# Splitting expert weights in place, mixing from one difference, and writing out the routed blocks, in a new order of work

## The diff under test

- The high and low parts of the routed experts are written straight into `W`; the buffer in HBM, its stores and its loads are gone. Experts 0 to 4 are split in phase one, once the tiles under their place are done; experts 5 to 7 (twelve pieces) are split during the first six blocks of phase two, with `Ws` as the landing place of the raw pieces. TensorE waits at each routed block, on a register's value, for the pieces of its expert.
- Mixing: ScalarE wrote two scaled copies for each of k, v, r (and k, r in c) and VectorE added them. Now ScalarE writes one `h`, VectorE takes one difference `d` and forms each mix as `d * share + h_late`, in two instructions of 256 columns.
- The routed blocks of TensorE are written out instead of looped; VectorE's and ScalarE's first nine blocks are written out.
- The order of all engines' lists, the banks and the counts of matmuls of ones are new; more places can hold such matmuls.

```diff
-WARM = dict(t_turn={0: 26, 1: 8, 3: 11}, t_k={0: 6, 1: 7}, t_v={3: 9}, t_o={0: 3, 1: 2}, e_g0={6: 14}, down={0: 8})
+WARM = dict(t_turn={0: 24}, t_k={0: 7}, t_o={0: 6}, c_turn={0: 14}, c_cr={0: 7, 1: 8}, d_turn={0: 11}, d_yT={7: 12}, e_u3={6: 7, 7: 5}, down={0: 9, 1: 8, 2: 9})
...
+EARLY = E_S + 5
+EARLY_PIECES = EARLY * PIECES
...
-            def store_pair(j):
-                def step(p):
-                    if p >= E_S:
...
-                        sp.dma_start(pairs_dram[:, :, at:at + SPLIT], pair[j % 2][:]).then_inc(S["pair_out"][j], 16)
...
-                sp.dma_start(W[:, e], pairs_dram[:, :, e * EXPERT_COLS:(e + 1) * EXPERT_COLS]).then_inc(S["b_weights"][0], 16)
...
+            def load_raw(n):
+                if n < EARLY_PIECES:
+                    after(sp, S["p_lo"], n - 1)
+                    sp.dma_start(raw_of(n), expert_w[n]).then_inc(S["raw_in"][n % 2], 16)
+                else:
+                    sp.wait_ge(S["p_lo"], n - PIECES + 1)
+                    sp.wait_ge(S["e_down"], ITEMS * E_STEPS)
+                    sp.dma_start(raw_of(n), expert_w[n]).then_inc(S["late_in"][n % PIECES], 16)
...
+            for n in range(EARLY_PIECES, EARLY_PIECES + PIECES):
+                load_raw(n)
+            for b in range(AT_START):
                 load_x(b + 2, (b + 2) % UNROLL)
-                load_last_expert(b)
                 turn_h(b, b % 2)
+                for n in range(EARLY_PIECES + 2 * b + 2, EARLY_PIECES + 2 * b + 4):
+                    if EARLY_PIECES + PIECES <= n < ALL_PIECES:
+                        load_raw(n)
...
-                act_fn(now[:, c, :].rearrange("p (n t) -> p n t", n=NS), piece, ACT.Identity, bias=mixes[:, 2, m, c:c + 1], scale=mixes[:, 1, m, c:c + 1])
-                last = act_fn(late[:, c, :, 1:T1], piece, ACT.Identity, bias=mixes[:, 4, m, c:c + 1], scale=mixes[:, 3, m, c:c + 1])
+                last = act_fn(h[:, c, :, 1:T1], src[:, c * TOK:(c + 1) * TOK].rearrange("p (n t) -> p n t", n=NS), ACT.Identity,
+                              bias=V[ln + "_b"][c], scale=V[ln + "_g"][c])
...
+            def p_hi(n):
...
+                e = n // PIECES - E_S
+                if 0 <= e < over_t:
+                    act.wait_ge(S["t_x1"], ITEMS)
+                elif over_t <= e < over_c:
+                    act.wait_ge(S["c_x2"], ITEMS)
...
+                act_fn(split_of(n, 0), raw_of(n), ACT.Identity).then_inc(S["p_hi"], 1)
...
+            for b in range(AT_START):
                 silu(b, b % 2)
                 h_high(b, b % 2)
+                for n in range(EARLY_PIECES + 2 * b, min(EARLY_PIECES + 2 * b + 2, ALL_PIECES)):
+                    p_hi(n)
...
+            def step_of_h(d, h, ready):
+                v.tensor_tensor(d[:].rearrange("p c n t -> p (c n) t"), h[:, :, :, 1:T1].rearrange("p c n t -> p (c n) t"),
+                                h[:, :, :, 0:T].rearrange("p c n t -> p (c n) t"), ALU.subtract).then_inc(ready, 1)
+
+            def mix(dst, d, h, share, ready):
+                for c in range(HC):
+                    last = v.scalar_tensor_tensor(dst[:, c, :].rearrange("p (n t) -> p n t", n=NS), d[:, c], V[share][c], h[:, c, :, 0:T], ALU.mult, ALU.add)
+                last.then_inc(ready, 1)
...
+            def gate_up(b, k, expert, entries=()):
+                e, w = expert
+                pe.wait_ge(S["p_lo"], e * PIECES + (E_S + 1) * PIECES)
...
-            with pe.Fori(0, late) as group:
-                group_of_blocks(group)
-            pe.wait_ge(S["b_weights"][1], 16 * GROUPS_FROM)
-            with pe.Fori(late, GROUPS - 1) as group:
-                group_of_blocks(group)
...
+            for b in range(GROUPS_FROM, BLOCKS):
+                w |= dict(zip(entries_of(b), gate_up(b, b % 2, w[b], entries_of(b))))
+                down(b - 2, b % 2, w.pop(b - 2))
```

More of the change, by code:

```diff
@@ new lines @@
+EARLY_PIECES = EARLY * PIECES
+ALL_PIECES = E_ALL * PIECES
+UNUSED = 12288
+AT_START = GROUPS_FROM + UNROLL
+ROUTES = ITEMS // 2
+WARM = dict(t_turn={0: 24}, t_k={0: 7}, t_o={0: 6}, c_turn={0: 14}, c_cr={0: 7, 1: 8}, d_turn={0: 11}, d_yT={7: 12}, e_u3={6: 7, 7: 5}, down={0: 9, 1: 8, 2: 9})
+BANK = dict(t_k=(0, 1, 1, 0, 3, 0, 1, 0), t_v=(1, 0, 2, 1, 0, 1, 3, 1), t_r=(0, 0, 1, 0, 0, 0, 0, 2),
+            c_kk0=(1, 1, 3, 1, 3, 3, 0, 1), c_kk1=(0, 0, 1, 3, 3, 2, 2, 3), c_cr=(0, 0, 1, 3, 1, 0, 3, 3),
+            c_kk2=(1, 2, 0, 1, 2, 3, 0, 0), c_kk3=(0, 1, 1, 3, 0, 2, 2, 3), d_lg=(1, 0, 3, 0, 3, 2, 0, 0),
+            e_g0=(1, 3, 1, 1, 2, 2, 1, 0), e_u0=(2, 2, 1, 3, 1, 3, 1, 2), e_g1=(0, 2, 2, 2, 1, 0, 0, 2),
+            e_g2=(0, 0, 3, 0, 2, 3, 3, 0), e_g3=(1, 3, 1, 2, 3, 2, 2, 2), e_u1=(3, 0, 0, 0, 3, 2, 1, 1),
+            e_g4=(1, 0, 3, 0, 3, 3, 0, 0), e_u2=(3, 3, 2, 1, 0, 2, 3, 3), e_u3=(0, 1, 0, 3, 1, 0, 1, 1),
+            e_u4=(1, 2, 2, 3, 0, 1, 2, 2), r_prefix=(3, 0, 1, 0))
@@ L85, in build @@
             S[n] = [held.enter_context(nc.semaphore(f"{n}{k}")) for k in range(2)]
-        for n in PER_PIECE:
-            S[n] = [held.enter_context(nc.semaphore(f"{n}{j}")) for j in range(PIECES)]
-        pairs_dram = nc.dram_tensor("pairs", [P, 2, E_R * EXPERT_COLS], F16).ap()
+        S["raw_in"] = [held.enter_context(nc.semaphore(f"raw_in{k}")) for k in range(2)]
+        S["late_in"] = [held.enter_context(nc.semaphore(f"late_in{j}")) for j in range(PIECES)]
         rows = nc.dram_tensor("rows", [E_R * CAPACITY, ROW], F16).ap()
@@ L102, in build @@
         padded = [P, HC, NS, T1]
+        padded_off = [P, HC, NS, T]
         seqs = [P, SEQS, T]
@@ L146, in build @@
             raw = [sb(staging, f"raw{j}", [P, SPLIT]) for j in range(2)]
-            pair = [sb(staging, f"pair{j}", [P, 2, SPLIT], F16) for j in range(2)]
+            D0 = dict(dl=sb(staging, "d_dlt", [P, 2, SEQS, T]), kT=sb(staging, "d_kTt", seqs1), w_row=sb(staging, "d_w_row", seqs1))
             staged = before_staging - nc.sbuf_bytes_remaining
@@ L165, in build @@
                 st=p1("t_st", [P, NS, 6]), mv=p1("t_mvt", [P, NS, 2]), r=p1("t_rr", [P, 7, NS]),
-                xn=p1("t_xnt", tokmaj), hn=p1("t_hnt", tokmaj), **{"late" + n: p1("t_late" + n, padded) for n in "kvr"},
+                xn=p1("t_xnt", tokmaj), hn=p1("t_hnt", tokmaj), h=p1("t_ht", padded), d=p1("t_dt", padded_off),
                 mixv=p1("t_mv_", chan), mixr=p1("t_mr_", chan), mixk=p1("t_mk_", chan), th=p1("t_th", chan),
@@ L175, in build @@
                 st=p1("c_st", [P, NS, 6]), mv=p1("c_mvt", [P, NS, 2]), r=p1("c_rr", [P, 3, NS]),
-                xs=p1("c_xst", tokmaj), hn=p1("c_hnt", tokmaj), **{"late" + n: p1("c_late" + n, padded) for n in "kr"},
+                xs=p1("c_xst", tokmaj), hn=p1("c_hnt", tokmaj), h=p1("c_ht", padded), d=p1("c_dt", padded_off),
                 mixk=p1("c_mk_", chan), mixr=p1("c_mr_", chan),
@@ L217, in build, with raw_of, split_of @@
         E_STEPS = len(CHUNKS) // 2
-        MIXES = ["tm_mk", "tm_mv", "tm_mr", "cm_mk", "cm_mr"]
+        late_raw = [Ws[:].bitcast(F32).rearrange("p s a n -> p (s a n)")[:, j * SPLIT:(j + 1) * SPLIT] for j in range(PIECES)]
+        def raw_of(n):
+            return raw[n % 2][:] if n < EARLY_PIECES else late_raw[n % PIECES]
+        def split_of(n, part):
+            p, j = divmod(n, PIECES)
+            return Ws[:, p, part, j * SPLIT:(j + 1) * SPLIT] if p < E_S else W[:, p - E_S, part, j * SPLIT:(j + 1) * SPLIT]
         def after(eng, sem, i, per=1):
@@ L337, in first_x @@
                 sp.wait_ge(S["zeroed"], 16 * E_R * ROUTES)
-                for j in range(PIECES):
-                    sp.wait_ge(S["p_lo"][j], E_ALL)
-                    sp.wait_ge(S["pair_out"][j], 16 * E_R)
+                sp.wait_ge(S["p_lo"], EARLY_PIECES)
+                sp.wait_ge(S["d_xf"], ITEMS)
+                sp.wait_ge(S["d_x3"], ITEMS)
                 load_x(0, 0)
                 load_x(1, 1)
-            load_consts(); load_raw(1)(0); load_x_item(0); load_router(); load_attention(0); load_raw(3)(0); load_x_item(1)
@@ L345, in _ @@
[L345 to L348, removed]
@@ L366, in _ @@
-            load_raw(2)(9); store_pair(0)(9); store_base(6); store_pair(3)(9); store_pair(2)(9); first_x(); store_base(7)
-            for b in range(GROUPS_FROM):
+            load_x_item(0); load_residual_x(0); load_ctx(0); load_consts(); load_attention(0); load_attention(1)
+            load_router(); load_raw(0); load_raw(1); load_attention(2); zero_rows(7)(0); zero_rows(1)(0); zero_rows(0)(0)
+            zero_rows(3)(0); zero_rows(2)(0); zero_rows(5)(0); zero_rows(4)(0); zero_rows(6)(0); load_x_item(1)
@@ L370, in _ @@
                 turn_h(b, b % 2)
-            with sp.Fori(0, GROUPS - 1) as group:
+                for n in range(EARLY_PIECES + 2 * b + 2, EARLY_PIECES + 2 * b + 4):
+                    if EARLY_PIECES + PIECES <= n < ALL_PIECES:
+                        load_raw(n)
+            with sp.Fori(1, GROUPS - 1) as group:
                 for k in range(UNROLL):
@@ L483, in add_to_out @@
```

(177 more changed lines are left out.)

273 lines of the change are left out of this document (114 added, 159 removed).

## What the kernel has to compute

```python
hh = _time_shift(h)                                   # t; cm_mk, cm_mr likewise in c
k = (h * tm_mk + hh * (1 - tm_mk)) @ Wk.T             # v and r likewise
x = x + sigmoid(r) * wkv @ Wo.T
...
kk = (h * cm_mk + hh * (1 - cm_mk)) @ Wkey.T
x = x + sigmoid((h * cm_mr + hh * (1 - cm_mr)) @ Wcr.T) * (silu(kk) @ Wval.T)
...
topk_w, topk_i = top_k(sigmoid(xt @ w_router.T), 2)   # normalised to a sum of 1
out = sum over the two of topk_w * (silu(xt @ wg.T) * (xt @ wu.T)) @ wd.T
out = out + sum over the two shared experts of (silu(xt @ sg.T) * (xt @ su.T)) @ sd.T
```

## The kernel as it stood

| what | value |
|---|---|
| median of three runs | 644.8 us |
| profiled execution's own time, its span | 645.49 us, 643.7 us |
| mean granted TensorE clock | 0.981 |
| TensorE matmul busy | 590.7 us (92%), 3909 instructions |
| VectorE, ScalarE, GpSimd busy | 421.7, 378.8, 180.2 us |
| bytes moved by DMA | 110.93 MB |

### Profiler output for the unedited kernel

How to read it: one execution, slowest core, us unless ns; L and a number is a source line. 1 busy time by engine, 2 the same in 40 slices (tenths; PEclk the granted TensorE clock), 3 DMA queues, 4 the chain that set the end, 5 groups by cost and what they waited for, 6 DMA issues and landing times. The chain is left out here.

```text
span 643.7 us, 12939 instructions
## 1 busy us (share of the span) xinstructions
PE 590.7 (92%) x3909; PEld 457.2 (71%) x3910; DVE 421.7 (66%) x821; ACT 378.8 (59%) x646; POOL 180.2 (28%) x257
## 2 busy tenths in 40 slices
PE   6799889999999999999989887997999999999992
PEld 2477668888888888888978675854666665666661
DVE  3553697888889788878898797642545444545440
ACT  4796989978688877885984655321323333333320
POOL 3212343221633116310252012301232223322232
PEclk8999999999999999999999998998999999999996
DMA  6999622461254424384559969639877777777862
GB/s 216 400 413 391 262 80 63 132 178 37 85 156 156 152 83 146 132 299 148 188 197 308 347 221 310 216 83 169 121 121 118 111 120 113 119 119 119 121 104 38
DMA packets 126017, 110.93 MB, mean 172 GB/s; under 512 B 95504, under 2 KB 108688, under 8 KB 125584
## 3 DMA queue, kind: packets, MB, share of 16 engines
q1 hardware_dynamic: 118816, 100.85, 54.7%
q0 software_dynamic: 7152, 9.44, 9.0%
HBM read 45.19 MB, written 45.09 MB: 140 GB/s over the span
## 5 line engine op out<-in xcount | busy, mean ns | idle before, releaser
L1223 PE MATMUL psum<-xs,Ws 128*128 128x256 f16 x960 | 114.4, 275 | 8.6 <-DMA xs<-xrow 6.9
L1223 PEld LDWEIGHTS psum<-xs,Ws 128*128 128x128 f16 x960 | 94.4, 99 | 23.1 <-issue 4.8
L482 POOL DMA_INDIRECT out<-m_y,m_to x39 | 60.6, 1555 | 167.7 <-DMA out<-m_y,m_to 126.8
L1257 PE MATMUL psum<-W,m_x 128*128 x234 | 80.7, 345 | 7.8 <-issue 7.4
L1258 PE MATMUL psum<-W,m_x 128*128 x234 | 80.6, 345 | 0.0
L1259 PE MATMUL psum<-W,m_x 128*128 x234 | 80.4, 344 | 0.0
L1025 DVE TENSOR_TENSOR m_h<-m_sg,psum 128x512 f32<-128x512 f32 x39 | 26.8, 688 | 60.6 <-PE psum L1259 58.5
L1115 PE MATMUL psum<-c_mk_,aw_c 128*128 128x256 f32 x256 | 60.5, 382 | 1.6 <-DVE g_h L993 0.8
L671 ACT ACTIVATE m_sg<-psum 128x512 f32<-128x512 f32 x39 | 23.3, 597 | 62.6 <-PE psum L1259 62.6
L1257 PE MATMUL psum<-W,m_hT 128*128 x195 | 54.3, 279 | 5.9 <-DMA m_hT<-m_parts 5.9
L1122 PE MATMUL psum<-aw_c,c_st_ 128*128 128x256 f32 x256 | 58.0, 380 | 0.7 <-ACT c_st_ L581 0.7
(11 more groups left out here) (215 smaller groups left out, 1233.8 us busy)
## 6 DMA issues: line engine op xcount, KB each, us to landing
raw<-expert_w SPq DMA_DIRECT2D x40, 480.0 KB, 4.2
rows<-zeros SPq DMA_DIRECT2D x32, 544.0 KB, 11.2
pairs<-pair SPq DMA_DIRECT2D x32, 480.0 KB, 4.8
W<-pairs SPq DMA_DIRECT2D x7, 1920.0 KB, 11.0
xin<-x SPq DMA_DIRECT2D x8, 256.0 KB, 3.4
xres<-x SPq DMA_DIRECT2D x8, 256.0 KB, 3.4
ctxin<-ctx SPq DMA_DIRECT2D x8, 256.0 KB, 3.2
out<-x SPq DMA_DIRECT2D x8, 256.0 KB, 3.2
```

The source lines that it names most:

```text
L482: g.indirect_dma_start(out=out, out_offset=bass.IndirectOffsetOnAxis(ap=M["to"][at6][:], axis=0), in_=M["y"][at6 % 3][:], in_offset=None, ...
L1223: last = pe.matmul(ps[:, m * TOK:(m + 1) * TOK], Ws[:, s, part, at:at + P], x_part[c], start=(c == 0 and part == 0 and x_part is high), st ...
L1257: pe.matmul(ps, x_of(0, c), w_of(0, c), start=(c == 0), stop=False)
```

## On the chip

The edit cost 2.5% of the run time.

The median is 661.6 us (658.6 to 665.6, four runs) against 644.9 us: 1.025 times the kernel before, interval 1.021 to 1.029. Forecast were 630 us. The profiled execution took 658.64 us, its span is 656.9 us (before: 643.7).

What follows compares the result with a forecast made beforehand. TensorE was taken to set the end, so time could come only from where it stands still or runs matmuls of ones. Three gains: 645 - 5 - 5 - 5, or 630 us, in a range of 618 to 641 us.

Steps and rivals of the forecast that it cites:

- Written-out blocks, 5 us gained: Loop of routed blocks: TensorE loses 7.4 us to issue, about 1 us per group turn; writing out gains 5 us.
- The early items, 5 us gained: First 120 us: the new mix takes about 9 us per item off ScalarE, adds roughly 3 to VectorE; 5 us gained.
- The end of phase one, 5 us gained: From 360 to 400 us TensorE idles 9.5 us; without the pairs' stores and reloads the shared-row wait shrinks; 5 us gained.
- The strongest way to a slower end: TensorE waits for most bunched splits, twenty late in phase one, twelve in six routed blocks: 20 us lost, 650 us; slower 0.11.

## Afterwards

### Why the prediction was wrong

Forecast were 630 us, 15 under the kernel before; measured were 661.6. The main cause of the loss is the twelve pieces of expert weights loaded and split during the first routed blocks: without them the kernel took 651.4 us, 10.2 less. Phase one, up to the first routed matmul, lost another 5.3 us of the profiled span. And of the 15 us that were to be gained, three terms of 5, none showed in the time. Each term failed at a step of its own. The first took ScalarE's load for the cause of TensorE's idle time, the second left out what the splits in place put at the same spot, and the third took TensorE alone to set the pace of phase two. The largest cost, the late pieces, stood beside the sum as an unlikely rival and not in it.

**The limit of phase two was misread.** I took TensorE alone to set the end there, so that each of its breaks had a price. The chain of the profile before does run through its matmuls from 490 to 624 us. But two other chains run at the same pace. GpSimd adds each block's rows to the output with a scatter that waits until the scatter before has landed, median 4.3 us from issue. The page before has 126.8 us of GpSimd's idle time put down to that:

```profile
L482 POOL DMA_INDIRECT out<-m_y,m_to x39 | 60.6, 1555 | 167.7 <-DMA out<-m_y,m_to 126.8
```

The scatters behind the ninth come every 5.02 us before the change and 5.10 after, and between 5.01 and 5.13 us in six variants. SyncE, in turn, issues the transposes of each block's rows, and reads a row number into a register for each block. One block of its list before the change:

```profile
498.10 1.20 SPq L317 DMA_TRANSPOSE m_x<-rows  x1
499.49 0.43 SPq L318 DMA_DIRECT2D m_ends<-rows  x1
500.13 1.38 SPq L325 DMA_TRANSPOSE m_hT<-m_parts  x1
503.08 1.22 SPq L317 DMA_TRANSPOSE m_x<-rows  x1
```

From 490 to 600 us this list takes 5.07 us a block with no pause of over 0.3 us (5.20 us after the change). A block of TensorE takes 4.89 us, and 5.1 with its breaks. The three are in balance, so taking TensorE's breaks away could buy next to nothing.

**Written-out blocks, 5 us gained.** With the blocks written out alone the old kernel took 649.7 us, 4 more. TensorE's waits stayed at 13.7 us in sum: issue fell from 7.4 to 2.4, and waits for rows that SyncE's list turns took its place, while that list took 5.21 us a block instead of 5.07. The break was misread as well. TensorE's timeline of the kernel before shows it:

```profile
503.48 0.38 PE L1259 MATMUL psum<-W,m_x 128*128 x1
504.94 0.39 PE L1257 MATMUL psum<-W,m_x 128*128 x1 [1.09 <-issue]
```

It lies behind the sixth matmul of a group's first block, where the code reads three expert numbers into registers (at 502.36, 503.38 and 504.20 us), and not at the loop's turn: there a group's first block starts 4.88 us behind the block ahead, as everywhere. The Trainium skill, in "Runtime: NRT & Kernel Launch", section "Instruction fetch mechanics", says that a taken branch whose target lies outside the two pages at hand stalls for its instructions, and that kernels prefer to be unrolled for it; this trace shows no such stall at the turns.

**The early items, 5 us gained.** ScalarE was busy 37.5 of 40 us from 80 to 120 us, and I took a busy engine for a limit. With the new mix alone in the old kernel ScalarE's work from 40 to 120 us fell from 71.0 to 51.5 us, TensorE's idle time in that stretch did not fall (6.6, then 8.1 us), and phase one ended at 423.6 us instead of 423.7. I take the early items to go at the pace of one chain of statistics, transposes, mixes and products; no run isolates it. In the changed kernel TensorE idles 19.2 us of the first 120, against 16.7.

**The end of phase one, 5 us gained.** Right was that the wait for the shared items' turned rows goes with the traffic: 6.9 us before, none after, at a DMA share of 0.30 instead of 0.95 from 360 to 400 us. But it was given back at once. The last item's time mix takes its last step at 302.8 us in the new order, 276.1 before, and routed weights may be written over its tiles only then. So VectorE starts the twenty splits of phase one between 304.7 and 387 us, five of them among the last item's scan steps, and TensorE waits 4.6 us for that item. Without any routed split phase one ended 1.9 us earlier in the profiled run, and the median fell by another 4.7 us, to 646.7. The other 3.3 us of phase one were not isolated: the new order was not run by itself. With the old mix put back, the new order took 695.5 us, which says that this order needs the new mix and no more.

**The strongest way to a slower end** was the right one: bunched splits, twenty in phase one and twelve in the first six routed blocks, priced at 20 us against 15 gained. The direction held, the mechanism only in part: VectorE's time was not what ran out (23.2 of 40 us busy from 460 to 500 us). Three things cost time instead. Four raw pieces of 480 KB go out ahead of the first block's turned rows (first scatter 18.4 us behind the first routed matmul; 14.4 without the pieces). The scatters land slower beside the rest (median 5.1 us instead of 4.3). And the list of SyncE takes 9.8 us longer from the third block to the twelfth. How the 10.2 us divide among them is not shown. Spread over twelve blocks, the same pieces let TensorE's stretch end 6 us sooner and left the time at 660.8 us, as the scatters then landed in 5.6 us (median, 440 to 490 us) and ended last. The Trainium skill, in "Trainium Kernel Development and Optimization", section "Key Constraints", says that DMAs of all issuing engines run interleaved on the same sixteen engines; the landing times agree. The old kernel may have paid for traffic at the same place, with its last expert's weights in three parts (first scatter 18.3 us behind the first routed matmul); no run took these away.

### What to carry to other kernels

Before a break of the busiest engine is priced, look for serial chains that run at nearly the same pace: here scatters of 5.0 us and the list of SyncE of 5.1 us beside blocks of 4.9 us, so that what TensorE no longer lost at its breaks it waited for elsewhere (13.7 us in sum, with the loop or without). The list of an engine that only issues transfers is one of these chains, though its instructions do not count as busy. An engine that is 94% busy, as ScalarE in the early items, need not be the limit: ask what the idle engine's next instruction waits for. Saved traffic counts by where it was: 5.8 MB of loads, with their splits, cost 10 us in the first routed blocks, while 31 MB less over the whole kernel brought nothing that the time shows.

### What was not expected of the hardware

Loads in the background lengthen a dependent scatter a little each time, and that adds up: 4.3 us became 5.1 (two pieces to a block) and 5.6 (one to a block, for twice as long). Reading three expert numbers into registers behind one another stopped TensorE for 0.6 to 1.3 us at each group. With the blocks written out and one number read at each, 2.4 us of issue were left in all, 1.6 of them ahead of the first routed block. In the changed kernel, after the stop of 2.44 us that ends at 471.17 us, matmuls of 512 columns went from 0.38 to 0.63 us apiece: the granted clock was 0.50 from 472.4 to 475.6 us, the lower of its two levels (1.2 GHz), and 1.00 from there to 500 us (2.4 GHz).
